# Turning the gated rows by DMA instead of on TensorE, with new call orders in the scan part of a two-layer Mamba2 and MoE kernel

## The chip, the cores and the metric

The kernel runs on one core of a Trainium2 chip, in one launch. The metric is device time in microseconds (us); the times shown are medians of several runs. The engines are TensorE (PE in the rows; PEld is its weight load), VectorE (DVE), ScalarE (ACT), GpSimd (POOL) and SyncE (SP), which only issues DMAs. They run at the same time and are held together by semaphores.

## The reference

Two Mamba2 layers run over 8 sequences of 512 tokens with 256 features, each with a layer norm ahead and a residual behind; then comes a mixture of 8 experts, of which each token takes two, and a last norm. What matters here is the end of one Mamba2 layer:

```python
y = y + Dp[None, None, :, None] * xh
y = y.reshape(b, l, D_INNER)
y = y * jax.nn.silu(z)
y = y * jax.lax.rsqrt(jnp.mean(y * y, -1, keepdims=True) + EPS) * rms_w
return y @ out_w.T
```

D_INNER is 512: 8 heads of 64. The gated product `y * silu(z)` is called g below. The last product contracts over the 512 features, so TensorE needs g with the features on the partitions, while it is made with tokens on the partitions. Something must transpose it.

## The kernel before

One pair of sequence and layer is a **unit**: 16 units, u = 0 to 15, each of four **chunks** of 128 tokens (c[0] to c[3]; c[4] is chunk 0 of the next unit). `schedule()` runs a prologue, the first unit, eight plain units (u = 1 to 8), six routed units (u = 9 to 14, which also route the finished tokens of a sequence to the experts), the final unit and an epilogue; the expert tiles come behind, from about 750 us on. Each engine has the order of its calls written out by hand in functions named `first`, `plain`, `routed` and `final`; each call waits on semaphores for what it needs, and an engine that waits holds all its later calls back. A unit works on two things at once: the scan of its own chunks, and the projections and convolution of unit u + 1.

TensorE's calls in a unit are: fills of two PSUM banks called pa (`dt`, `c4`, `c0` to `c3` for the convolution, `z0` to `z3` for the gate, `ln0`, `ln1` for transposes of the normalised input, in routed units also `t0`, `t1`, `lg`, `rk`); and per chunk `chunk_a` (four transposes of xs into the bank pt), `chunk_cb`, `chunk_s`, `chunk_z` (state products), `chunk_y` (16 matmuls, output py) and `chunk_d` (the out projection, 12 f16 matmuls into pm). `steps` makes cumulative sums of the decay rates of the next unit in pm, `turn_b` transposes B.

The way of g, per chunk, before: GpSimd's `gated` multiplies y and silu(z) in f32 (L2657). TensorE's `chunk_c` (L853) transposes it in four pieces into the bank pt, which `chunk_a` uses too; the table `USES` says whose turn it is. ScalarE's `chunk_c` (L1257) evicts pt as f16, scaled, into `gT[:, kq, 0]`; VectorE's `g_low` (L1678) makes the rest, f32 less f16, as a second f16 in `gT[:, kq, 1]`, and frees pt. TensorE's `chunk_d` (L871) multiplies both halves with the out weights. ScalarE's `squares` takes the mean square of g.

ScalarE also runs `softplus`, the first tap of each convolution (`conv_first`, L1209), the silus (`conv_silu` L1218 and following, `z_silu`), and `steps`, two exponentials of the cumulative sums, which raise `ex_ready`. Exponentials and silus are in different tables, and ScalarE loads a table when it changes (ACT_TABLE_LOAD).

SyncE has one loop over the units. Per plain unit it loads the residual (`hres`, 512 KB), stores the normalised rows of the last unit (`h`, 512 KB, after VectorE's `end_b`), stores the steps of the next unit (`step_rows`, 16 KB, after `ex_ready`) and waits until they have landed, spreads them to all partitions (`spread_steps`, L525, four times 512 KB, each after the scan of the chunk that used the buffer), stores `hx`, clears a piece of the answer (u = 2 to 11), and loads the rows for the norm of unit u + 3 (`hln`): seven or eight transfers of 512 KB a unit. All go through one hardware queue.

## Time and profile before

| | us |
|---|---|
| median of 3 runs | 1392.45 (1391.49 to 1394.0) |
| the profiled execution | 1394.54 |
| its span in the profile | 1392.5 |
| scan part, first to final unit | about 50 to 750 of the span |
| plain unit, mean of eight | 40.70 |
| routed unit, typical | 45.14 |

The profile is one execution; start times count from the start of its span. TensorE's mean granted clock over the span is 0.966 of its full 2.4 GHz. A wait row names what released the waiting engine, not whether the wait matters: on an engine that is not the longest it costs nothing by itself.

### The profile page before, as it was taken

Reading aid. Unit: us, or ns where it says so; the run is one execution under the profiler, and the core shown is the slowest. Engines: PE = TensorE matmul, PEld = TensorE weight load, DVE = VectorE, ACT = ScalarE, POOL = GpSimd, SP = SyncE. Lnnn points to the kernel's source line nnn. Section 1 sums busy time; section 2 is a strip of 40 time slices with the busy share of each in tenths; the row PEclk is TensorE's granted clock in tenths of the full one; section 3 lists DMA queues with packets and bytes.
Section 4 is the critical chain, followed back from the end, with each engine's and each line's share of the span. In section 5 each row is a group of like instructions: output and inputs, shape, how many; then the busy total and the mean of one; then the engine's idle time right before and its main releaser. Section 6 shows DMA issues by size and latency. Waiting matters only on the chain. (4 is left out here: it accounts for less than half of the span.)

```text
span 1392.5 us, 40595 instructions
## 1 busy us (share of the span) xinstructions
PE 1247.2 (90%) x13192; PEld 1024.2 (74%) x13193; DVE 1142.9 (82%) x2632; ACT 796.4 (57%) x1863; POOL 786.2 (56%) x743
## 2 busy tenths in 40 slices
PE   4889999999999999899977899999999999999980
PEld 2456666666666676676666789999999999999980
DVE  4889999999999999899986797869677967696656
ACT  5666666667666767576745434544545454445446
POOL 3467676677767787678776170707052707070771
PEclk9899999999999999899986999999999999999995
DMA  6213332334442323232224624232415241412554
GB/s 217 78 35 122 129 98 84 115 120 136 137 133 88 112 62 127 84 103 68 96 103 121 172 68 118 79 114 68 117 45 143 59 123 45 143 42 59 149 145 155
DMA packets 120721, 146.63 MB, mean 105 GB/s; under 512 B 47745, under 2 KB 103553, under 8 KB 120513
## 3 DMA queue, kind: packets, MB, share of 16 engines
q1 hardware_dynamic: 109504, 102.15, 24.5%
q0 software_dynamic: 10848, 42.32, 9.9%
q10 hardware_dynamic: 288, 1.19, 0.2%
q8 instruction: 39, 0.64, 0.2%
q14 instruction: 42, 0.34, 0.1%
HBM read 98.83 MB, written 37.47 MB: 98 GB/s over the span
## 5 line engine op out<-in xcount | busy, mean ns | idle before, releaser
L1111 PE MATMUL pe<-arena 128*128 128x128 f16 x3408 | 216.8, 221 | 25.7 <-issue 15.1
L1111 PEld LDWEIGHTS pe<-arena 128*128 128x128 f16 x3408 | 200.2, 99 | 33.0 <-issue 29.9
L1111 PE MATMUL pa<-arena 128*128 128x128 f16 x3408 | 215.3, 220 | 2.1 <-issue 1.1
L1111 PEld LDWEIGHTS pa<-arena 128*128 128x128 f16 x3408 | 197.9, 98 | 2.6 <-issue 1.3
L1136 PE MATMUL py<-arena 128*128 (+1 forms) x1704 | 197.6, 273 | 2.1 <-DVE arena L2363 2.1
L1572 ACT ACTIVATE arena<-pe,arena 128x128 f32<-128x128 f32 x568 | 161.2, 370 | 57.3 <-PE pe L1111 57.0
L1705 DVE SCALAR_TENSOR_TENSOR arena<-pa,arena 128x511 f32<-128x511 f32 (+2 forms) x240 | 178.7, 745 | 11.3 <-ACT arena L1209 5.2
L1136 PEld LDWEIGHTS py<-arena 128*128 128x128 f16 x1704 | 163.5, 98 | 20.3 <-issue 2.6
L1744 DVE TENSOR_TENSOR_SCAN arena<-arena,pe 128x512 f32<-128x512 f32 x128 | 148.7, 1203 | 3.2 <-issue 1.8
L2557 POOL TENSOR_SCALAR arena<-arena 128x1536 f16<-128x1536 f32 (+2 forms) x35 | 45.1, 1288 | 167.6 <-DVE arena L2363 152.5
L833 PEld LDWEIGHTS py<-arena 128*128 128x128 f32 x1024 | 124.2, 197 | 17.9 <-issue 9.1
L833 PE MATMUL py<-arena 128*128 128x64 f32 x1024 | 129.5, 281 | 1.5 <-DVE arena L1752 1.0
L686 PE MATMUL pa<-arena 128*128 128x512 f16 x480 | 120.9, 393 | 9.6 <-DVE arena L1705 9.5
L2657 POOL TENSOR_TENSOR arena<-arena 128x512 f32<-128x512 f32 x64 | 88.5, 1383 | 66.5 <-DVE arena L1771 66.4
L2315 DVE SCALAR_TENSOR_TENSOR pm<-pa,arena 128x128 f32<-128x128 f32 x284 | 80.3, 350 | 52.5 <-ACT arena L1572 48.7
L1578 ACT ACTIVATE arena<-pm 128x512 f16<-128x512 f32 x71 | 42.4, 597 | 131.0 <-DVE pm L2315 131.0
L2315 DVE SCALAR_TENSOR_TENSOR pz<-pa,arena 128x128 f32<-128x128 f32 x284 | 80.3, 351 | 32.9 <-ACT arena L1572 32.0
L871 PE MATMUL pm<-arena 128*128 128x256 f16 x768 | 100.2, 283 | 7.8 <-DVE arena L1678 7.1
L1578 ACT ACTIVATE arena<-pz 128x512 f16<-128x512 f32 x71 | 42.4, 597 | 111.6 <-DVE pz L2315 111.6
L694 PE MATMUL pa<-arena 128*128 128x512 f16 x384 | 95.0, 390 | 3.4 <-ACT arena L1198 2.0
L871 PEld LDWEIGHTS pm<-arena 128*128 128x128 f16 x768 | 76.6, 102 | 25.6 <-DVE arena L1678 10.2
L2847 POOL DMA_INDIRECT arena<-answer,arena x64 | 61.2, 956 | 54.6 <-issue 54.6
(306 smaller groups left out, 2535.8 us busy)
## 6 DMA issues: line engine op xcount, KB each, us to landing
arena<-step_rows SPq DMA_DIRECT2D x64, 512.0 KB, 6.0
arena<-in_w_exp POOLq DMA_DIRECT2D x32, 768.0 KB, 4.9
arena<-queue SPq DMA_DIRECT2D x74, 129.5 KB
answer<-arena SPq DMA_DIRECT2D x71, 128.0 KB, 1.7
arena<-in_x SPq DMA_DIRECT2D x16, 512.0 KB, 6.5
answer<-zeros SPq DMA_DIRECT2D x10, 512.0 KB, 4.8
arena<-h SPq DMA_DIRECT2D x9, 512.0 KB, 6.1
h<-arena SPq DMA_DIRECT2D x8, 512.0 KB, 3.0
```

What stands on the lines that cost most here:

```text
L686: ins = pe.matmul(bank[:, :], win[:, l, b, d, OX + c * P:OX + (c + 1) * P], uT[:, vq, a, d, :], start=(n == 0), stop=(n == len(passes) - 1))
L694: ins = pe.matmul(bank[:, :], uT[:, vq, a, d, k * P:(k + 1) * P], win[:, l, b, d, 0:DI], start=(n == 0), stop=(n == len(passes) - 1))
L833: ins = pe.matmul(py[:, h * HD:(h + 1) * HD], mix[:, kq, h, :], dtx[:, kq, h, :], start=True, stop=True)
L871: ins = pe.matmul(OUT, gT[:, c.kq, a, t, :], wout[:, c.layer, b, t, :], start=(n == 0), stop=(n == len(passes) - 1))
L1111: ins = pe.matmul(bank[:, f * P:(f + 1) * P], w_split[:, p, hl, d * 2 * FF + col:d * 2 * FF + col + P], x_hl[:, r, x, d * P:(d + 1) * P], ...
L1136: ins = pe.matmul(py[:, 0:D], a[:, b, f, :], part(p, hl, W1N + f * D, D), start=(half == 0 and n == 0), stop=(half == 1 and n == len(passe ...
L1572: ins = e.activation(sg[:, half, f, :], GATE[half][:, f * P:(f + 1) * P], ACT.Silu, bias=b1a[:, bass.ds(ex_, 1), ff], scale=1.0 / S1)
L1578: e.activation(acth[:, r, 4 * half:4 * half + 4].rearrange("p f t -> p (f t)"), GLU[half][:, :], ACT.Copy).then_inc(hi_done[half], 1)
L1705: ins = dve.scalar_tensor_tensor(acc[:, mq, s:T], pa[bank][:, 0:T - s], cw[:, l, ct, TAPS - 1 - s:TAPS - s], acc[:, mq, s:T], ALU.mult, AL ...
L1744: dve.tensor_tensor_scan(flat[:, h * T:(h + 1) * T], step_b[:, c.k, h * T:(h + 1) * T], IDENT4[:, :], 0.0, ALU.mult, ALU.add).then_inc(sca ...
L2315: ins = dve.scalar_tensor_tensor(GLU[half][:, f * P:(f + 1) * P], VALUE[half][:, f * P:(f + 1) * P], b1v[:, bass.ds(ex_, 1), ff], sg[:, ha ...
L2657: pool.tensor_tensor(g[:, kq], y2[:, kq], zs[:, c.q, k].rearrange("p (h d) -> p h d", h=NH), ALU.mult).then_inc(g_ready, 1)
```

## The change

g no longer passes TensorE and PSUM. ScalarE's new `g_high` copies it from SBUF to f16 in `g_hl[:, kq, 0]`; `g_low`, moved from VectorE to GpSimd in units 0 to 14 (VectorE keeps it in unit 15), makes the rest in `g_hl[:, kq, 1]` and raises `gl_ready`; SyncE's new `turn_g` issues one DMA transpose of both halves, 128 x 1024 f16 (256 KB), into gT, and `chunk_d` waits for that. The scale SG moves into the copy of xs (the squares are scaled back). With `chunk_c` gone, pt belongs to `chunk_a` alone and `USES` goes. `chunk_d` of chunk 3 moves into the next unit (`Chunk(st, -1)`). SyncE's loop is replaced by an order for each kind of unit, and the orders of all other engines are rewritten; `log_table`, the load of the table for exp and log, is its own call ahead of `softplus`.

```diff
@@ -512,6 +509,14 @@
                 row = DUMMY + (2 + s) * P
                 sp.dma_start(queue[row:row + P, :], zeros[:, :]).then_inc(stored[s], 16)
 
+            def turn_g(u, k):
+
+                n = NK * u + k
+                sp.wait_ge(gl_ready, n + 1)
+                at_least(sp, out_full, n - 1)
+                sp.dma_start_transpose(gT[:, k % 2].rearrange("p a c t -> p (a c) t"),
+                                       g_hl[:, k % 2].rearrange("p a n -> p (a n)")).then_inc(g_turned[k % 2], 16)
+
             def store_steps(v):
 
                 sp.wait_ge(ex_ready, v + 1)
...
+            def plain_unit(u):
+
+                turn_g(u, 0)
+                store_steps(u + 1)
+                if u + 3 <= MAMBA_UNITS:
+                    load_hln(u + 3)
+                clear(u)
+                spread_steps(u + 1, 0)
+                turn_g(u, 1)
+                load_hres(u)
+                store_h(u)
+                spread_steps(u + 1, 1)
+                spread_steps(u + 1, 2)
+                turn_g(u, 2)
+                spread_steps(u + 1, 3)
+                turn_g(u, 3)
+                store_hx(u)
+
+            def routed_unit(u):
+
+                turn_g(u, 0)
+                store_steps(u + 1)
+                spread_steps(u + 1, 0)
+                spread_steps(u + 1, 1)
+                if u + 3 <= MAMBA_UNITS:
+                    load_hln(u + 3)
+                clear(u)
+                spread_steps(u + 1, 2)
+                turn_g(u, 1)
+                spread_steps(u + 1, 3)
+                turn_g(u, 2)
+                load_hres(u)
+                turn_g(u, 3)
+
+            first_unit(0)
+            for u in range(1, NB + 1):
+                plain_unit(u)
...
-            def chunk_c(c):
-
-                pe.wait_ge(g_ready, c.n + 1)
-                pe.wait_ge(pt_free, c.use("o"))
-                gk = g[:, c.kq].rearrange("p h d -> p (h d)")
-                for t in range(NCT):
-                    ins = pe.transpose(pt[:, t * P:(t + 1) * P], gk[:, t * P:(t + 1) * P], ident[:, :])
-                ins.then_inc(pt_full, 1)
-
             def chunk_d(c):
 
-                pe.wait_ge(pt_free, c.use("o") + 1)
+                pe.wait_ge(g_turned[c.kq], c.turned())
                 at_least(pe, out_free, c.n)
                 if c.st.first and c.k == 0:
...
+                if c.k != 1:
+                    at_least(e, xw_ready, 3 * c.u + {0: 0, 2: 1, 3: 2}[c.k])
+                e.activation(xs[:, kq].rearrange("p h d -> p (h d)"), pt[:, :], ACT.Copy,
+                             scale=SG).then_inc(pt_free, 1)
+
+            def g_high(c):
                 kq = c.kq
-                e.wait_ge(pt_full, c.use("o") + 1)
-                e.activation(gT[:, kq, 0].rearrange("p c t -> p (c t)"), pt[:, :], ACT.Copy, scale=SG).then_inc(gh_ready, 1)
+                e.wait_ge(g_ready, c.n + 1)
+                at_least(e, g_turned[kq], c.turned() - 16)
+                e.activation(g_hl[:, kq, 0], g[:, kq].rearrange("p h d -> p (h d)"), ACT.Copy).then_inc(gh_ready, 1)
 
             def squares(c):
...
@@ -1675,9 +1727,8 @@
             def g_low(c):
 
                 dve.wait_ge(gh_ready, c.n + 1)
-                dve.scalar_tensor_tensor(gT[:, c.kq, 1].rearrange("p c t -> p (c t)"), pt[:, :], SG,
-                                         gT[:, c.kq, 0].rearrange("p c t -> p (c t)"), ALU.mult,
-                                         ALU.subtract).then_inc(pt_free, 1)
+                dve.tensor_tensor(g_hl[:, c.kq, 1], g[:, c.kq].rearrange("p h d -> p (h d)"), g_hl[:, c.kq, 0],
+                                  ALU.subtract).then_inc(gl_ready, 1)
 
             def dt_first(st):
                 l, v = st.next_layer, st.u + 1
...
+            def g_low(c):
+
+                pool.wait_ge(gh_ready, c.n + 1)
+                pool.tensor_tensor(g_hl[:, c.kq, 1], g[:, c.kq].rearrange("p h d -> p (h d)"), g_hl[:, c.kq, 0],
+                                   ALU.subtract).then_inc(gl_ready, 1)
 
```

SyncE in plain unit 7 before: L550 residual, L553 h, L518 steps stored, L525 spreads, L559 hx, L562 clear, L485 norm rows.

```order
L550 DMA arena<-hx 128x4x256
L553 DMA h<-arena 128x4x256
L518 DMA step_rows<-arena 32x128
L525 DMA arena<-step_rows 128x1024
L559 DMA hx<-arena 128x4x256
L562 DMA answer<-zeros 128x4x256
L485 DMA arena<-h 128x4x256
L525 DMA arena<-step_rows 128x1024 x3
```

SyncE in a plain unit after: L517 is `turn_g` for chunks 1, 2 and 3, L523 the store of the steps, L482 norm rows, L573 clear, L530 spreads, L555 residual, L561 h, L567 hx.

```order
L523 DMA step_rows<-arena 32x128
L482 DMA arena<-h 128x4x256
L573 DMA answer<-zeros 128x4x256
L530 DMA arena<-step_rows 128x1024
L517 DMA_TRANSPOSE arena<-arena 128x8x128
L555 DMA arena<-in_x 128x4x256
L561 DMA h<-arena 128x4x256
L530 DMA arena<-step_rows 128x1024 x2
L517 DMA_TRANSPOSE arena<-arena 128x8x128
L530 DMA arena<-step_rows 128x1024
L517 DMA_TRANSPOSE arena<-arena 128x8x128
L567 DMA hx<-arena 128x4x256
```

The transposes stand between the 512 KB transfers; the one for chunk 2 has eight issues between it and the store of the steps, and the h store moves from ahead of that store to behind it.

TensorE at the end of a plain unit before: L666 `ln0`, L853 `chunk_c`, L820 `chunk_z`, L833 `chunk_y`, L780 `chunk_a`, L871 `chunk_d`, L792 `chunk_cb`, L694 `z3`.

```order
L666 MATMUL pa<-ident,arena 128x128 x4
L853 MATMUL pt<-ident,arena 128x128 x4
L820 MATMUL pz<-arena 128x256 x2
L833 MATMUL py<-arena 128x64 x8
L780 MATMUL pt<-ident,arena 128x128 x4
L666 MATMUL pa<-ident,arena 128x128 x4
L871 MATMUL pm<-arena 128x256 x12
L853 MATMUL pt<-ident,arena 128x128 x4
L792 MATMUL pe<-arena 128x128
L694 MATMUL pa<-arena 128x512 x6
L871 MATMUL pm<-arena 128x256 x12
```

TensorE at the same place after: L846 `chunk_a`, L879 `turn_b`, L732 `ln0` and `ln1`, L858 `chunk_cb`, L899 `chunk_y`, L928 `chunk_d` of chunks 1 and 2, L760 `z3`.

```order
L846 MATMUL pt<-ident,arena 128x128 x4
L879 MATMUL pm<-ident,arena 128x64 x4
L732 MATMUL pa<-ident,arena 128x128 x4
L858 MATMUL pe<-arena 128x128
L899 MATMUL py<-arena 128x64 x8
L732 MATMUL pa<-ident,arena 128x128 x4
L928 MATMUL pm<-arena 128x256 x12
L760 MATMUL pa<-arena 128x512 x6
L928 MATMUL pm<-arena 128x256 x12
```

Where the last call was `chunk_d` of chunk 3, it is now that of chunk 2, and nothing but the next unit's calls stands behind it.

ScalarE around the step exponentials (L1241, L1242) in a plain unit before: L1257 is the eviction of g, L1220 to L1222 the silu of c4, L1209 the first tap of c1.

```order
L1257 ACTIVATE arena<-pt 128x512
L1241 ACTIVATE arena<-pm 32x127
L1242 ACTIVATE arena<-pm 128x80
L1220 ACT_TABLE_LOAD
L1220 ACTIVATE arena<-arena 64x512
L1221 ACTIVATE arena<-arena 64x512
L1222 ACTIVATE arena<-arena 64x512
L1209 ACTIVATE arena<-pa,arena 128x512
```

ScalarE around them (L1284, L1285) after: L1250 is the first tap of c2 and c3, L1305 `g_high`, L1259 a conv silu, L1311 `squares`, L1268 a z silu.

```order
L1250 ACTIVATE arena<-pa,arena 128x512
L1305 ACTIVATE arena<-arena 128x512
L1259 ACTIVATE arena<-arena 128x512
L1311 ACTIVATE arena<-arena 128x512
L1250 ACTIVATE arena<-pa,arena 128x512
L1284 ACT_TABLE_LOAD
L1284 ACTIVATE arena<-pm 32x127
L1285 ACTIVATE arena<-pm 128x80
L1259 ACT_TABLE_LOAD
L1259 ACTIVATE arena<-arena 128x512
L1268 ACTIVATE arena<-pa 128x512
```

The exponentials have moved from ahead of the first silu to between silus, behind the first tap of c3, with a table load on each side.

## Rows read from the trace of the kernel before

**Rows 1.** The page's first part: engine, busy us, share of the span, instructions

```profile
PE 1247.2 (90%) x13192; PEld 1024.2 (74%) x13193; DVE 1142.9 (82%) x2632; ACT 796.4 (57%) x1863; POOL 786.2 (56%) x743
```

**Rows 2.** Busy time by unit (window, us, busy us of each engine, clock, DMA share, GB/s)

```profile
97.04:137.60 40.56, 38.44 (x277) 26.80 (x275) 37.62 (x60) 27.02 (x55) 27.97 (x27) 1.00 0.34 105
...
381.39:422.64 41.25, 38.94 (x280) 27.00 (x277) 38.75 (x61) 26.90 (x54) 28.74 (x29) 1.00 0.37 116
...
512.44:557.58 45.14, 41.95 (x309) 30.30 (x308) 41.63 (x109) 31.66 (x64) 36.08 (x37) 1.00 0.33 107
557.58:608.68 51.10, 46.25 (x309) 33.29 (x308) 44.60 (x110) 31.48 (x64) 36.01 (x37) 0.90 0.26 83
```

**Rows 3.** Groups by line, 0 to 800 us: busy us, mean ns; idle

```profile
L1209 ACT ACTIVATE arena<-pa,arena 128x512 f32<-128x512 f32 x80 | 61.7, 773 | 22.9 <-PE pa L686 22.3
...
L1678 DVE SCALAR_TENSOR_TENSOR arena<-pt,arena 128x512 f16<-128x512 f32 x64 | 43.6, 682 | 8.3 <-ACT arena L1257 8.0
...
L2572 POOL TENSOR_TENSOR arena<-arena 128x512 f16<-128x512 f32 x34 | 39.7, 1187 | 6.2 <-ACT arena L1198 6.1
...
L1218 ACT ACTIVATE arena<-arena 128x512 f32<-128x512 f32 x64 | 40.0, 626 | 23.9 <-DVE arena L1705 23.6
...
L1220 ACT ACT_TABLE_LOAD x16 | 20.5, 1283 | 0.3
```

**Rows 4.** Groups of waits, 90 to 700 us: total us, times, longest

```profile
PE pt L853 <- POOL arena L2657: 13.7, 23, 2.6
...
PE pm L871 <- DVE arena L1678: 7.1, 7, 1.9
```

**Rows 5.** Stretches of 3 us in the unit of 51.10 us, columns as rows 2

```profile
572.00:575.00 3.00, 3.00 (x10) 1.52 (x10) 2.45 (x11) 1.61 (x3) 1.17 (x2) 0.50 0.65 170
575.00:578.00 3.00, 3.00 (x16) 2.14 (x15) 1.82 (x2) 0.02 (x1) 1.00 (x1) 0.55 0.98 350
```

**Rows 6.** TensorE's timeline: start, us, instructions, [idle time before them and its releaser]

```profile
91.48 0.66 PE L853 MATMUL pt<-ident,arena 128*128 128x128 f32 x4 [2.27 <-POOL arena L2657]
91.97 1.46 PE L694 MATMUL pa<-arena 128*128 128x512 f16 x6
...
362.52 0.66 PE L853 MATMUL pt<-ident,arena 128*128 128x128 f32 x4
363.02 1.46 PE L694 MATMUL pa<-arena 128*128 128x512 f16 x6
364.31 1.90 PE L833 MATMUL py<-arena 128*128 128x64 f32 x16
366.25 1.48 PE L871 MATMUL pm<-arena 128*128 128x256 f16 x12
367.57 0.60 PE L780 MATMUL pt<-ident,arena 128*128 128x128 f32 x4
...
568.40 1.11 PE L853 MATMUL pt<-ident,arena 128*128 128x128 f32 x4 [2.61 <-POOL arena L2657]
```

**Rows 7.** SyncE's timeline in one plain unit: start, us, DMAs issued

```profile
364.61 1.01 SPq L485 DMA_DIRECT2D arena<-h  x1
365.66 6.29 SPq L525 DMA_DIRECT2D arena<-step_rows  x3
372.05 0.38 SPq L550 DMA_DIRECT2D arena<-hx  x1
```

**Rows 8.** DMA issues of that unit, a routed unit, the whole: KB, us to landing

```profile
h<-arena SPq DMA_DIRECT2D x1, 512.0 KB, 3.0
...
arena<-h SPq DMA_DIRECT2D x1, 512.0 KB, 5.9
arena<-hx SPq DMA_DIRECT2D x1, 512.0 KB, 7.4
...
step_rows<-arena SPq DMA_DIRECT2D x1, 16.0 KB, 1.4
...
arena<-arena SPq DMA_TRANSPOSE x71, 2.5
```

More of the change, by code:

```diff
@@ L2741, in routed @@
[L2741 to L2768 removed]
+                g_low(c[2])
@@ new lines, in routed @@
+            def routed(st):
+                c = [Chunk(st, k) for k in range(NK + 1)]
+                x_w(c[1])
+                end(st)
+                x_d(c[1])
+                gated(c[0])
+                x_dt(c[1])
+                g_low(c[0])
+                old_state(c[1])
+                x_dt(c[2])
+                scatter_before(st, 0, 1)
+                add_xd(c[1])
+                rsqrt_x1(st)
+                x_d(c[2])
+                gated(c[1])
+                x_w(c[2])
+                scatter_before(st, 1, 2)
+                old_state(c[2])
+                scatter_before(st, 2, 3)
+                scatter_before(st, 3, 4)
+                g_low(c[1])
+                x_d(c[3])
+                add_xd(c[2])
+                scatter_before(st, 4, 5)
+                rsqrt_ln(st.u + 2)
+                scatter_before(st, 5, 6)
+                gated(c[2])
+                scatter_before(st, 6, 7)
+                x_dt(c[3])
+                g_low(c[2])
+                add_xd(c[3])
+                x_w(c[4])
+                x_dt(c[4])
+                u_low(st.u + 2, st.q, st, "ln0")
+                gated(c[3])
+                scatter_before(st, 7, 8)
+                u_low(st.u + 2, st.q, st, "ln1")
+                g_low(c[3])
+                x_d(c[4])
```

619 lines of the change are left out of this document (280 added, 339 removed).

## Prediction

> **What bounds the kernel now.** I read the share of the span first: TensorE is busy 90% of it, VectorE 82%, ScalarE and GpSimd little over half [rows 1]. A share is a mean over stages, so the second view is busy time by unit of the scan part, which is all that the change touches [rows 2]. The eight plain units run from 97.04 to 422.64 us, 40.70 us each; one has 38.4 us of TensorE and 37.6 us of VectorE: two engines a little short of full, and TensorE the longer. The 2.1 to 2.3 us in which TensorE does nothing are read from the groups of waits: for g from GpSimd ahead of the transposes of g (13.7 us between 90 and 700 us) and for the low half from VectorE ahead of the out projection (7.1 us) [rows 4]; over 14 units that is 1.5 us each, and 0.6 us is left for other causes. A routed unit is 45.14 us with 41.95 us of TensorE and 41.63 us of VectorE. One routed unit took 51.10 us [rows 2]: TensorE stood 2.61 us for g [rows 6], and then its granted clock was 0.50 (the 1.2 GHz level) and 0.55 in the stretches after [rows 5]; in that unit TensorE's busy time is 46.25 against 41.95 us, so such a fall costs 4.3 us beside the idle time that brought it. A gap of 2.27 us at 89 us was not followed by a longer matmul: the next fill of this kind takes 1.46 us as ever [rows 6]. So a gap is cheap up to some 2.3 us and dear from 2.6 us.
>
> **What the change removes.** Per chunk, the four transposes of g on TensorE, the eviction on ScalarE, and the low half on VectorE (0.68 us for one [rows 3]). By the start times in the timeline the four transposes hold TensorE 0.50 us (362.52 to 363.02 [rows 6]). Per plain unit TensorE loses 4 x 0.48 = 1.9 us and is left with 38.4 - 1.9 = 36.5; VectorE, whose instructions overlap by nearly a tenth, loses 4 x 0.6 = 2.4 and is left with 35.2. The two waits of 1.5 us go too, and so does the sharing of one PSUM bank by two kinds of transposes.
>
> **What it adds on engines.** ScalarE's new copy from SBUF is like the conv silu, 0.63 us, and stands for an eviction of the same size, so about nothing. GpSimd takes the low half: its nearest row, the same subtraction to f16, is 1.19 us [rows 3], 4.8 us more per unit. GpSimd has 28.0 us in a plain unit [rows 2], so 32.8 of 40: hidden. In a routed unit it has 36.1, so 40.9 of 45. The order of ScalarE's calls also shows a thing that the diff does not say: the step exponentials now stand behind a silu, so they get a table load ahead of them and one behind, 1.28 us each [rows 3]. Both are covered by ScalarE's idle time (27 us busy in 40 [rows 2]) except that the first lies between TensorE's cumulative sums and the store of the steps, and that is on the path that I find below.
>
> **What it adds on the DMA queue.** Four DMA transposes of 256 KB per unit, issued by SyncE into the queue that also carries seven transfers of 512 KB per unit. No row shows a transpose of this size. The kernel's own 71 of 128 KB land 2.5 us after issue; a 16 KB store alone lands after 1.4, a 512 KB one alone after 3.0 [rows 8]. So a lone 128 KB transpose has some 1.1 us of transfer, 256 KB at most 2.2; as plain bytes it would be half of (3.0 - 1.4), 0.8. I take 1.5, the middle, and keep both ends. For transfers in a row: the load issued at 364.61 landed 5.9 us later at 370.5, three spreads and the residual load followed, and the last of them, issued at 372.05, landed at 379.45 [rows 7, 8]. Four in 9.0 us is 2.25 each. The top rate in a stretch is 350 GB/s [rows 5], 1.5 us each. They land in the order of issue, each the later the longer the train ahead. I take 1.8.
>
> **Where it lands on the path.** In a plain unit the transpose for chunk 2 is issued behind the whole train, and the last product of TensorE's unit, the out projection of chunk 2, waits for it; TensorE has nothing else to do then. The train starts only when the steps of the next unit are stored and have landed, because SyncE waits for that. Counted from the start of a unit:
> - The out projection of chunk 2 comes when all other matmuls are done: it holds TensorE 1.3 us (366.25 to 367.57 [rows 6]), so at 36.5 - 1.3 = 35.2, plus 0.6 for other waits: 35.8.
> - From the fill of c3 on, TensorE has before it: five fills of 1.4, two products y of 1.9, two out projections of 1.3 [rows 6], and eight small groups, of which one is an xs transpose of 0.5; the small ones I estimate at 4.2 together by that. Sum 7.0 + 3.8 + 2.6 + 4.2 = 17.6. So c3 starts at 35.2 - 17.6 = 17.6.
> - The steps are ready after c3's fill 1.4, its first tap on ScalarE 0.77, the table load 1.28 [rows 3] and two exponentials of some 0.2 each, an estimate from the pace of ScalarE's smaller instructions: 3.8, at 21.4.
> - Store and its landing 1.4 and 0.1 of issue: 22.9. First load 3.0: 25.9. Then clear, spread 0, transpose 1, residual load, h store, spreads 1 and 2, transpose 2: 6 x 1.8 + 2 x 1.5 = 13.8. Transpose 2 lands at 39.7. The h store waits for the normalised rows of VectorE, which in the new order end with about five sixths of its calls done, at some 29; the queue reaches it at 32, so it doesn't hold.
>
> So TensorE stands 39.7 - 35.8 = 3.9 us ahead of the last product of the unit. That is over the gap of 2.61 us behind which the clock fell, at a place that recurs in each plain unit. The unit then lasts 36.5 + 0.6 + 3.9 + 4.3 = 45.3 us instead of 40.7: +4.6, in eight units +37. Slower matmuls move c3 and the train alike, so the gap doesn't close by itself.
>
> **The rest.** The first unit loses its own waits for g (the gap of 2.27 us among them [rows 6]) and its transposes, and gets fewer transfers ahead: -3. In routed units VectorE and TensorE hand the conv banks to each other, so removing 1.9 us of TensorE shortens little where VectorE's taps are late; the two table loads stand between c2's and c3's first tap, which costs 0 to 0.6. I take 0, with bounds -2 and +2 each: from the sums above a full gain would be the 2.4 us that VectorE loses. The unit of 51.10 us may lose its fall, -5.9, or another may get one. Final unit and expert tiles: 0, within 3.
>
> **Sum.** The profiled execution took 1394.5 us, 2.1 above the median of the three runs; against it, 1394.5 + 37 - 3 = 1428.5, and I say 1428. In this main case the bounds are gaps of 2.6 and 5.5 us: +3.3 and +6.2 per unit, so 1418 to 1441 from the plain units, 1412 to 1446 with the rest.
>
> **A rule weighed.** The Trainium skill (Advanced Engine Details and Errata, X-Bar Transpose) says transposing DMAs run about as fast as plain ones, some 90% of a copy. No row here has one of 256 KB, and the 2.5 us of the small ones is mostly fixed. By that rule a transpose of 256 KB costs 0.9 instead of 1.5, the train is 1.2 us shorter and the gap 2.7 us, on the edge. It bears on the second rival. VectorE: DVE Perf Modes, Rules for kernel authors, sends 128x128 transposes to TensorE where PSUM will do and to the DMA crossbar otherwise, which speaks against this change; the 0.50 us for four on TensorE against 2.5 us for one DMA agree.
>
> **Rivals.**
> - *No wait, a faster kernel (the other side).* If transfers run at the 1.5 us of the top rate and transposes at 0.8, and the table load is hidden because ScalarE is ahead, transpose 2 lands at 21.4 - 1.3 + 1.5 + 3.0 + 9.0 + 1.6 = 35.2, before TensorE comes. Then a unit is bound by TensorE at 36.5 + 0.6, with some friction 37.7: -3.0 in eight units, -24, -3 for the first: 1367; with the fall in the routed unit gone 1361. For it: 350 GB/s is seen. Against: seven landings in a row never kept that pace.
> - *A wait below the fall.* Transpose 2 lands between 36 and 38: a gap up to 2.3 us and no fall. Unit 36.5 + 0.6 + 1.5 = 38.6 to 39.5: -2 to -1.2, times eight and -3: 1375 to 1382, up to 1390 if the routed units lose a little. This decides at a landing 1.5 us before the one that I reckon.
> - *Plain units gain, routed units fall.* No wait in plain units (-24 -3), but the added table loads and GpSimd's 40.9 us open gaps over 2.6 us in the five routed units, each 4.3 plus the gap: up to +30: 1390 to 1400.
>
> **How the numbers follow.** Main case 0.54, no wait 0.15, wait below the fall 0.21, routed falls 0.10. The likeliest gives 1428. Two measurements of this kernel differ by some 0.2% without cause, 2.8 us, so faster means under 1389.7. Faster: 0.15 + 0.19 + 0.03 = 0.37. Same: 0.01 + 0.04 = 0.05. Slower: 0.54 + 0.04 = 0.58. Range: 1364 leaves out half of the first rival, 1446 the top of the main case: 1364 to 1446. The main case by itself is 1412 to 1446.
>
> **What would show it.** Right: in each plain unit TensorE's longest wait stands ahead of the last out projection, released by a DMA, 2.6 to 5.5 us, and the clock of the unit is 0.85 to 0.92; units of 44 to 47 us; transpose 2 is issued near 33 and lands near 40. Wrong: units under 40 us at clock 1.00; no waits for a DMA in the scan part; steps stored before 20 us; transposes that land 2.5 us after issue in the midst of the train, which would mean that the queue doesn't make them wait. The sum is wrong above all if the train is shorter by 1.5 us, since the 4.3 us per unit hang on it.

## The result and the profile after

The changed kernel takes 1418.62 us (median of 4, 1412.06 to 1422.66), the kernel before beside it 1393.22 (1391.49 to 1395.18). The ratio is 1.0177, 95% interval 1.0134 to 1.0221: slower by 1.8%, and inside the range. The profiled span grew by 22.4 us, from 1392.5 to 1414.9. The way there was not the one forecast, though. By stretches of the scan part (unit 14 is the sixth routed unit):

| us | before | after | difference | forecast |
|---|---|---|---|---|
| first unit | 44.9 | 46.8 | +1.9 | -3 |
| eight plain units | 325.6 | 324.6 | -1.0 | +37 |
| routed units 9 to 13 | 231.2 | 243.5 | +12.3 | 0 |
| unit 14 to the first expert matmul | 100.4 | 110.5 | +10.1 | 0 |

The page of after, engines and two groups (line, busy us and mean ns, idle time before them), against [rows 1]:

```profile
PE 1238.4 (88%) x12936; PEld 1012.7 (72%) x12937; DVE 1120.7 (79%) x2572; ACT 835.9 (59%) x1891; POOL 845.4 (60%) x803
...
L752 PE MATMUL pa<-arena 128*128 128x512 f16 x480 | 131.7, 417 | 32.3 <-DVE arena L1756 31.9
...
L928 PE MATMUL pm<-arena 128*128 128x256 f16 x768 | 110.7, 302 | 40.6 <-DMA arena<-arena 29.2
```

TensorE and VectorE are less busy than before, and the kernel is longer: the work went, and waits came, 29.2 us for the turned g (L928) and 31.9 us for VectorE's taps (L1756, the other three taps of each convolution), ahead of the conv fills (L752). Busy time by unit of after (columns as [rows 2]): plain units 1, 2, 4 and 7, then routed units 10, 11 and 13:

```profile
99.16:137.52 38.36, 35.76 (x261) 25.15 (x260) 34.95 (x58) 29.34 (x54) 32.00 (x32) 1.00 0.43 118
137.52:179.46 41.94, 37.37 (x261) 26.12 (x259) 33.77 (x56) 29.23 (x54) 32.52 (x32) 0.96 0.50 139
...
219.93:258.31 38.38, 35.76 (x262) 25.17 (x260) 33.65 (x56) 29.23 (x54) 31.22 (x31) 1.00 0.49 151
...
338.70:381.21 42.51, 38.84 (x261) 27.27 (x259) 34.33 (x56) 29.39 (x54) 31.31 (x31) 0.92 0.47 137
...
469.43:516.21 46.78, 42.11 (x294) 29.79 (x293) 39.85 (x103) 34.24 (x65) 39.33 (x40) 0.93 0.45 122
516.21:566.10 49.89, 40.96 (x293) 29.02 (x293) 44.11 (x104) 34.31 (x65) 40.67 (x41) 0.93 0.51 118
...
616.15:667.30 51.15, 42.61 (x293) 29.81 (x293) 46.16 (x106) 34.23 (x65) 40.64 (x41) 0.87 0.37 103
```

In the plain units TensorE has 35.8 us of work at the full clock, where it had 38.4; the units are as long as before because TensorE waits in them, and because its clock falls behind some of the waits. In routed units 11 and 13 VectorE is busier than before (44.1 and 46.2 against 41.6), although it lost the low halves; in unit 10 it is not (39.9). TensorE's timeline of after (start, us, instructions, [idle time before]), the waits of units 1, 2, 4, 5, 6 and 7, and those of routed unit 11:

```profile
134.67 1.48 PE L928 MATMUL pm<-arena 128*128 128x256 f16 x12 [2.46 <-DMA arena<-arena]
...
174.99 2.62 PE L928 MATMUL pm<-arena 128*128 128x256 f16 x12 [4.57 <-DMA arena<-arena]
...
255.46 1.48 PE L928 MATMUL pm<-arena 128*128 128x256 f16 x12 [2.62 <-DMA arena<-arena]
...
294.20 2.37 PE L928 MATMUL pm<-arena 128*128 128x256 f16 x12 [2.83 <-DMA arena<-arena]
...
334.45 1.69 PE L928 MATMUL pm<-arena 128*128 128x256 f16 x12 [2.87 <-DMA arena<-arena]
...
378.37 1.48 PE L928 MATMUL pm<-arena 128*128 128x256 f16 x12 [3.03 <-DMA arena<-arena]
...
533.79 2.74 PE L752 MATMUL pa<-arena 128*128 128x512 f16 x6 [5.25 <-DVE arena L1756]
...
539.27 1.47 PE L928 MATMUL pm<-arena 128*128 128x256 f16 x12 [1.92 <-ACT arena L1285]
```

The wait that was forecast is there, ahead of the out projection of chunk 2 and released by a DMA, in each of the eight plain units: 2.46, 4.57, 2.98, 2.62, 2.83, 2.87, 3.03 and 3.31 us. In each routed unit TensorE waits for the taps of c0 ahead of the fill of c2, 2.45 and 2.55 us in units 9 and 10, 5.2 us in 11 to 14, and then again for the step exponentials (L1285).

Below, a turn is one `turn_g`, the DMA transpose of one chunk's g; turn 2 is that of chunk 2. Plain unit 6 starts at 298.67. SyncE's timeline in it (start, us of issue):

```profile
318.18 0.32 SPq L523 DMA_DIRECT2D step_rows<-arena  x1
319.59 0.38 SPq L482 DMA_DIRECT2D arena<-h  x1
...
321.17 2.40 SPq L517 DMA_TRANSPOSE arena<-arena  x1
...
325.14 2.45 SPq L530 DMA_DIRECT2D arena<-step_rows  x2
327.69 1.97 SPq L517 DMA_TRANSPOSE arena<-arena  x1
```

Its DMA issues (KB each, median us to landing):

```profile
arena<-h SPq DMA_DIRECT2D x1, 512.0 KB, 4.3
...
arena<-arena SPq DMA_TRANSPOSE x2, 6.5
step_rows<-arena SPq DMA_DIRECT2D x1, 16.0 KB, 1.4
```

The transpose for chunk 2 was issued at 327.69 and landed 6.7 us later, at 334.4, just as the matmul at 334.45 begins; four transfers of 512 KB issued before it had not landed when it was issued. The one for chunk 0, with nothing ahead of it, landed 3.0 us after its issue.

In the first unit ScalarE's copy of g of chunk 3 holds the z silu behind it, and TensorE waits 5.11 us for that. In the last unit TensorE waits 3.40 us for the turn of unit 14's chunk 3.

### The profile page after: what moved, and what is told of

It is laid out like the page before. It is cut to its first block and busy times, and to the rows that moved or that the text cites. A ratio compares the mean times of both kernels' runs of the same rounds, so it can differ in the third digit from the quotient of the medians.

```text
span 1414.9 us, 40194 instructions
## 1 busy us (share of the span) xinstructions
PE 1238.4 (88%) x12936; PEld 1012.7 (72%) x12937; DVE 1120.7 (79%) x2572; ACT 835.9 (59%) x1891; POOL 845.4 (60%) x803
## 5 line engine op out<-in xcount | busy, mean ns | idle before, releaser
L1152 PEld LDWEIGHTS pa<-arena 128*128 128x128 f16 x3408 | 198.7, 99 | 2.0 <-DVE pm L2354 2.0
L1756 DVE SCALAR_TENSOR_TENSOR arena<-pa,arena 128x511 f32<-128x511 f32 (+2 forms) x240 | 178.1, 745 | 13.5 <-ACT arena L1250 7.8
L1795 DVE TENSOR_TENSOR_SCAN arena<-arena,pe 128x512 f32<-128x512 f32 x128 | 148.7, 1203 | 17.9 <-DMA arena<-step_rows 17.6
L752 PE MATMUL pa<-arena 128*128 128x512 f16 x480 | 131.7, 417 | 32.3 <-DVE arena L1756 31.9
L2596 POOL TENSOR_SCALAR arena<-arena 128x1536 f16<-128x1536 f32 (+2 forms) x35 | 44.9, 1284 | 171.0 <-DVE arena L2402 153.5
L928 PE MATMUL pm<-arena 128*128 128x256 f16 x768 | 110.7, 302 | 40.6 <-DMA arena<-arena 29.2
L899 PE MATMUL py<-arena 128*128 128x64 f32 x1024 | 130.7, 283 | 2.0 <-issue 1.1
L899 PEld LDWEIGHTS py<-arena 128*128 128x128 f32 x1024 | 124.8, 198 | 9.3 <-issue 5.2
L928 PEld LDWEIGHTS pm<-arena 128*128 128x128 f16 x768 | 79.6, 107 | 69.8 <-DMA arena<-arena 33.7
L752 PEld LDWEIGHTS pa<-arena 128*128 128x128 f16 x480 | 46.5, 105 | 90.8 <-DVE arena L1756 37.3
L1250 ACT ACTIVATE arena<-pa,arena 128x512 f32<-128x512 f32 x80 | 62.0, 775 | 71.1 <-PE pa L752 70.6
L2694 POOL TENSOR_TENSOR arena<-arena 128x512 f32<-128x512 f32 x64 | 82.5, 1289 | 26.8 <-DVE arena L1822 26.7
```

What stands on the lines that cost most here:

```text
L752: ins = pe.matmul(bank[:, :], win[:, l, b, d, OX + c * P:OX + (c + 1) * P], uT[:, vq, a, d, :], start=(n == 0), stop=(n == len(passes) - 1))
L899: ins = pe.matmul(py[:, h * HD:(h + 1) * HD], mix[:, kq, h, :], dtx[:, kq, h, :], start=True, stop=True)
L928: ins = pe.matmul(OUT, gT[:, c.kq, a, t, :], wout[:, c.layer, b, t, :], start=(n == 0), stop=(n == len(passes) - 1))
L1152: ins = pe.matmul(bank[:, f * P:(f + 1) * P], w_split[:, p, hl, d * 2 * FF + col:d * 2 * FF + col + P], x_hl[:, r, x, d * P:(d + 1) * P], ...
L1250: e.activation(acc[:, mq], pa[bank][:, :], ACT.Identity, scale=cw[:, l, ct, TAPS - 1:TAPS], bias=cb[:, l, ct:ct + 1]).then_inc(acc_init, 1)
L1756: ins = dve.scalar_tensor_tensor(acc[:, mq, s:T], pa[bank][:, 0:T - s], cw[:, l, ct, TAPS - 1 - s:TAPS - s], acc[:, mq, s:T], ALU.mult, AL ...
```

## The experiments

Each is the changed kernel with the edit shown. Sums are of the same stretches as in the table above, from one profiled execution each. The plain units of the changed kernel and of the three runs that edit only routed units are the same code and take 324.6, 328.5, 331.9 and 327.6 us: a few us in one stretch are not yet an effect.

**The queue of the plain units** (324.6 us in eight). SyncE's load of the residual and store of h move behind turn 2 and the last spread, so two transfers of 512 KB fewer stand ahead of turn 2.

```diff
                 turn_g(u, 1)
-                load_hres(u)
-                store_h(u)
                 spread_steps(u + 1, 1)
                 spread_steps(u + 1, 2)
                 turn_g(u, 2)
                 spread_steps(u + 1, 3)
+                load_hres(u)
+                store_h(u)
```

> Edit: in plain units SyncE issues the residual load and the h store behind the transpose of chunk 2 and the last spread instead of ahead of them; all else as in the changed kernel. Theory Q (that transpose lands late because of the 512 KB transfers ahead of it in the queue): it lands two transfers, 3 to 3.6 us, earlier; TensorE's wait of 2.5 to 4.6 us ahead of the last out projection goes or falls under 0.8; no fall of the clock in plain units; plain units about 37 to 38.5 instead of 40.6 us, 16 to 28 us faster than the changed kernel (1391 to 1403). Rival G (it is late because GpSimd makes the low half late, the issue waits for that): issue and landing move by less than 1 us, the wait stays over 2 us, time within 5 us of the changed kernel. Rival V (VectorE becomes the bound): the wait goes, but units stay over 39.5 us.

Measured: 1393.71 us, ratio 1.0017 (1.0001 to 1.0032). Plain units of this run (columns as before):

```profile
174.03:209.91 35.88, 35.67 (x262) 25.20 (x260) 33.89 (x57) 29.32 (x54) 31.75 (x32) 1.00 0.53 151
...
286.09:324.20 38.11, 35.76 (x262) 25.15 (x260) 34.92 (x58) 29.24 (x54) 32.01 (x32) 1.00 0.59 154
```

The first has no wait for a turn, so that TensorE is busy in all but 0.2 us of it; the second still has one of 2.35 us, unit 7 one of 1.89, the other six none over 0.9. Eight units take 301.8 instead of 324.6 us, and the kernel is 25 us shorter, as theory Q expected; the clock still falls in units 1 and 4 (0.96), without such a wait. That the queue ahead of turn 2 cost the plain units their gain is shown. The mean, 37.7, is that of the first rival, "no wait".

**The routed units, one edit at a time** (243.5 us in five). First: VectorE's statistics for the norm move from the head of the unit behind the taps of c3.

```diff
-                ln_stats(st.u + 2, st.h + 1, st.q)
...
                 taps(st, "c3", ch1)
                 ch1.close()
                 next_state(c[2])
+                ln_stats(st.u + 2, st.h + 1, st.q)
```

> Edit: in routed units VectorE's norm statistics stand behind the taps of c3, as in the kernel before, instead of first; all else as in the changed kernel. Theory A (the tiny VectorE instructions at the head of a routed unit are held up by GpSimd's run of instructions there: 2.98 us instead of 0.17, and the taps of c0 come late, so TensorE waits 5.25 us for the bank of c2): the tiny instruction is back at 0.17 to 0.2 us, TensorE's wait ahead of c2 falls by 3 us or more, routed units from about 50 to 46 us, the kernel 15 to 25 us faster than the changed kernel (1394 to 1404). Rival B (the wait ahead of c2 comes of ScalarE's table loads or of the taps' own order): the wait ahead of c2 stays within 1 us of 5.25 and the time within 5 us of the changed kernel.

Measured: 1411.4 us, 1.0141 (1.0107 to 1.0175). The tiny instruction is back at 0.17 us in every unit. The wait for the taps is 2.4 to 2.6 us in every routed unit, where it was 5.2 in most; in unit 11:

```profile
536.57 2.70 PE L752 MATMUL pa<-arena 128*128 128x512 f16 x6 [2.55 <-DVE arena L1756]
```

Five units take 238.5 (-5.0), and unit 14 to the first expert matmul 105.8 (-4.7). That is half of the wait, and 7 us of the kernel where theory A expected 15 to 25.

Second: ScalarE's step exponentials move ahead of the silu of c4.

```diff
                 chunk_a(c[3])
+                steps(st)
                 conv_silu(st, "c4")
                 conv_first(st, "c1")
                 conv_silu(st, "c0")
                 conv_first(st, "c2")
-                steps(st)
```

> Edit: in routed units ScalarE's step exponentials stand ahead of the first silu, so the two extra table loads go; all else as in the changed kernel. If the table load on the way from the sums to the out projection of chunk 0 is a cause of its own (TensorE waits 1.6 to 2.0 us there in each routed unit): that wait goes, and the step rows are stored some 10 us earlier; 1.5 to 3 us less in each of five or six units, 8 to 18 us faster than the changed kernel. If that wait is only what the late c2 leaves behind: the wait goes but the unit keeps its length, within 4 us of the changed kernel.

Measured: 1438.18 us, 1.0335 (1.0271 to 1.04); five units 256.1. The wait of the out projection for the exponentials is gone, but ScalarE now stands for TensorE's cumulative sums and holds the first tap of c1 back. The five units lose 12.6 us where a gain was expected: the cure costs more than the wait.

Third: the first tap (ScalarE) and the other taps (VectorE) of c0 go ahead of the end of the finished rows (ScalarE's `end_scale`, VectorE's `end_add`).

```diff
+                conv_first(st, "c0")
                 end_scale(st)
                 g_high(c[0])
-                conv_first(st, "c0")
...
                 dt_last(st, ch1)
+                taps(st, "c0", ch1)
                 end_add(st)
                 chunk_b1(c[1])
                 ch3 = s3_stats(st)
-                taps(st, "c0", ch1)
```

> The changed kernel with the taps of c0 early in routed units alone. Under theory C the wait ahead of c2 shrinks by the 3.9 us of the calls that now stand behind, from 5.25 to 1 to 2 us, below the length at which the clock fell, and the routed units lose 3 to 5 us each: 1395 to 1405. If the hold-up by GpSimd at the head of the unit is needed for it to go, the wait stays over 2.5 us and the time within 6 us of the changed kernel.

Measured: 1421.2 us, 1.021 (1.0181 to 1.0239). The fill of c2 no longer waits, the out projection of chunk 0 waits 2.5 to 4.1 us for the exponentials instead of 1.6 to 2.0; five units 235.7 (-7.8), while the plain units (whose code is untouched) and the last stretch are 3.0 and 2.4 us longer, and the kernel is not faster: 1395 to 1405 was expected.

**Edits together.** With the queue mended: the statistics late as well; those and the exponentials early; the statistics late and c0 early; those and the exponentials early.

> Norm statistics late in routed units and the transpose of chunk 2 ahead of the residual load and the h store in plain units; the step exponentials stay where the changed kernel has them. Moving the exponentials cost 20 us alone. If that is a loss of its own in the routed units (the silu of c4 waits for the sums and the first tap of c1 behind it), this kernel is faster than the one with all three edits (1386) by 5 to 15 us: 1371 to 1381. If the loss was the changed kernel's spread of clock falls in plain units, the two are the same within 4 us.

Measured: 1387.25 us, 0.9953 (0.9936 to 0.997); five units 240.4. Waits of 2.5 us for the taps (3.6 in unit 9) and 1.7 for the exponentials stay, and both products behind them run at the halved rate (2.7 us instead of 1.46).

> The three edits together (norm statistics late and step exponentials early in routed units, transpose of chunk 2 ahead of the residual load and the h store in plain units). If the three causes are separate, the gains add: 1418 less 20, 10 and 20, about 1368, which would be under the kernel before by 25 us. If they share what they save, it is no better than the best single one by more than 10 us.

Measured: 1386.32 us, 0.9981 (0.9947 to 1.0014); five units 241.7. No better than without the early exponentials, and far from the 1368 of separate gains; why they cost 20 us alone and nothing here is open.

> As the kernel with two edits (norm statistics late, transpose of chunk 2 early), and in routed units VectorE's taps of c0 stand ahead of the residual add, the first gate product and the statistics of the routed rows, with ScalarE's first tap of c0 moved ahead to match. Theory C (what is left of TensorE's wait ahead of c2, 2.45 to 2.56 us in each routed unit, comes of VectorE's calls ahead of the taps of c0, and the fall of the clock behind it costs some 4 us more): the wait goes or is under 1 us, no fall of the clock there, routed units 43 to 45 us instead of 46.7 to 49, 15 to 25 us less than the kernel with two edits. Rival D (the routed unit is bound by VectorE's sum, 42 to 43 us, and the wait only shifts): the wait moves to another place and the units stay within 1 us.

Measured: 1388.52 us, 0.9963 (0.9945 to 0.9981); five units 240.7. The wait for the taps is gone and comes back at the exponentials, as rival D expected, and the units stay at 48 us. TensorE's timeline of this run:

```profile
561.92 2.72 PE L928 MATMUL pm<-arena 128*128 128x256 f16 x12 [4.07 <-ACT arena L1285]
```

> As the kernel with c0 early (1388.5), and in routed units the step exponentials ahead of the first silu on ScalarE, so that no extra table loads are left there. Theory S (with c0 early, TensorE's wait in a routed unit has moved to the out projection of chunk 0, 4.07 us, because its PSUM bank is read by the exponentials, which stand behind two silus, a first tap and a table load on ScalarE): that wait goes or is under 1 us, the clock stays up, routed units 43 to 45 us instead of 47 to 49, 15 to 25 us less: 1364 to 1374. The edit cost 20 us alone, where the sums came later than the silu's place; here they come within 1 us of it. If the edit costs for another reason, this kernel is slower than 1388.

Measured: 1403.35 us, 1.0068 (1.0045 to 1.0091); five units 253.9. Now neither of the two waits is there; the fill of c3 waits, and the transposes of the finished rows behind it:

```profile
567.67 1.47 PE L752 MATMUL pa<-arena 128*128 128x512 f16 x6 [3.51 <-DVE arena L1756]
...
572.45 0.73 PE L775 MATMUL pa<-ident,arena 128*128 128x128 f32 x4 [2.44 <-DVE arena L1756]
```

**The routed units with the conv chain first.** Queue mended, statistics late, the two edits at the ends (next heading), and in routed units the taps of c0 and c1 ahead of VectorE's sum of the rows, ScalarE's copies of g and scaling of rows later, the out projection of chunk 0 behind the fill of c3 and a state product. The diff has VectorE's calls.

```diff
                 dt_last(st, ch1)
-                end_add(st)
+                taps(st, "c0", ch1)
                 chunk_b1(c[1])
+                taps(st, "c1", ch1)
+                end_add(st)
                 ch3 = s3_stats(st)
-                taps(st, "c0", ch1)
                 chunk_b2(c[1])
-                taps(st, "c1", ch1)
```

> Plain units and ends as in the former; norm statistics late; in routed units the whole chain of the convolution first: ScalarE makes the first taps of c0 and c1 with the silu of c4 between them ahead of g, xs and the residual scale, VectorE the taps of c0 and c1 ahead of the residual add, the row statistics and the second gate product, TensorE the out projection of chunk 0 behind the fill of c3 and the state product. Theory H (the routed unit is held by hand-overs between TensorE's two banks, ScalarE's first taps and VectorE's taps, so that undoing one wait shows the next: ahead of c2, of the out projection of chunk 0, of c3): all three waits are under 1.5 us at once, the clock stays up, routed units 43 to 45.5 us, 1365 to 1378 for the kernel. Rival D (VectorE's sum bounds the unit): units stay at 47 to 48 us and the waits come back elsewhere, 1383 to 1392.

Measured: 1400.0 us, 1.0063 (1.0041 to 1.0085); five units 250.2. The wait for the taps is 1 us, and another is there, ahead of a state product that waits for VectorE's state update (L1829), so that neither theory's units (43 to 45.5, 47 to 48) came, but 50 us:

```profile
568.16 1.83 PE L886 MATMUL pz<-arena 128*128 128x256 f32 x4 [4.41 <-DVE arena L1829]
```

**The two ends.** On top of the version with c0 and the exponentials early: in the first unit ScalarE's copy of g of chunk 3 behind a z silu and the evictions of the normalised input, in the last the out projection of unit 14's chunk 3 four calls later (the diff has TensorE's call first).

```diff
-                chunk_d(Chunk(st, -1))
...
+                chunk_d(Chunk(st, -1))
...
-                g_high(c[3])
...
+                g_high(c[3])
```

> As the former, and two waits at the ends: in the first unit ScalarE's copy of g of chunk 3 stands behind the evictions of the normalised input instead of ahead of them (TensorE waits 5.11 us there), in the final unit TensorE's out projection of the last unit's chunk 3 stands four small groups later (it waits 3.4 us for its transpose). If these waits are on the path: 4 to 8 us less than the former. If other waits take their place: within 2 us.

Measured: 1399.36 us, 1.0048 (1.0034 to 1.0062), 4 us below the version without, though the intervals overlap. Unit 14 and the last take 105.6 instead of 110.0, and the wait of 3.4 us is gone. In the first unit the wait of 5.1 us is gone and another has come, ahead of the next chunk's products:

```profile
95.70 0.79 PE L858 MATMUL pe<-arena 64*128 64x128 f32 x2 [4.68 <-DVE arena L1803]
```

The unit is 0.8 us shorter (46.5) and the one behind it, at a granted clock of 0.90, 1.7 us longer: that edit only shifted the wait.

> Transpose of chunk 2 early in plain units, taps of c0 early in routed units (norm statistics stay first, as in the changed kernel), and the two edits at the ends. If the savings seen one by one add (plain units 23 us; five routed units with c0 early 243.5 to 235.7 us; 4 us at the ends): 1380 to 1387, faster than the kernel before by 0.4 to 1.0%. If the ends' edits only shift waits, as the steps' edit did: 1387 to 1394.

This has the queue mended, c0 early and the ends. Measured: 1383.62 us, 0.9921 (0.9897 to 0.9944): 0.8% faster than the kernel before, inside the 1380 to 1387 expected if the savings add, and the best that was found. Plain units 302.9, routed 235.5, last 105.5. A plain and a routed unit:

```profile
325.68:362.70 37.02, 35.66 (x261) 25.13 (x259) 34.63 (x62) 29.30 (x54) 32.07 (x32) 1.00 0.61 156
...
541.67:588.79 47.12, 41.08 (x293) 29.38 (x293) 44.04 (x107) 34.37 (x65) 40.74 (x41) 0.96 0.37 112
```

**Order or mechanism in routed units.** The best version, with the routed calls of TensorE, ScalarE, VectorE and GpSimd put back into the order of before as far as it names them; g's halves and turns stay, and so does the late out projection of chunk 3. Of the diff, which touches some 60 calls, one move on TensorE and one on ScalarE:

```diff
+                chunk_d(c[1])
...
-                chunk_d(c[1])
...
+                steps(st)
                 conv_silu(st, "c4")
...
-                steps(st)
```

> The version with the late turn-2 neighbours of the plain units (the two reads of h and of the residual behind turn 2 and s3), with the first unit's and the last unit's two moves, and with the routed units' calls on TensorE, ScalarE, VectorE and GpSimd put back into the order of before; only the halves of g, the turns, and the last product moved behind them stay of the change there. It tells apart where the routed units' loss lies. Theory order: the loss came from the new order of the routed units' calls (the third fill behind the taps of c0, d0 behind the step exponentials); with the old order the five routed units sum to 229 to 236 us as before (231), and the kernel takes 1370 to 1383 us. Theory mechanism: the loss comes from what the split of g itself brings (GpSimd's added half beside VectorE, ScalarE's table loads, the turn that lands late); the routed units then stay at 240 us or more whatever the order, and the kernel takes 1386 us or more.

Measured: 1412.85 us, 1.0141 (1.0115 to 1.0167); plain units 296.9, routed 266.1 (48.6 us for unit 9, 54 for each of the others). TensorE's timeline in routed unit 11:

```profile
520.98 1.47 PE L752 MATMUL pa<-arena 128*128 128x512 f16 x6 [1.20 <-DVE arena L1756]
...
531.58 2.74 PE L928 MATMUL pm<-arena 128*128 128x256 f16 x12 [3.29 <-DMA arena<-arena]
534.12 2.77 PE L760 MATMUL pa<-arena 128*128 128x512 f16 x6
```

and SyncE's:

```profile
528.48 1.24 SPq L517 DMA_TRANSPOSE arena<-arena  x1
```

The wait for the taps is as short as before, 1.20 us, so the long one is a matter of the new order. But the out projection of chunk 1, at its old place, now stands 3.29 us for a turn that was issued at 528.48 and took 3.1 us to land, and it and the fill behind it run at half rate. By its numbers the run sides with the theory of the mechanism (266 against 240 or more): in this order there is no room for the longer way of g. It does not prove it. GpSimd's low half stood behind other work of GpSimd for 7 us after ScalarE's copy was ready, more than the 3.29 us of the wait; a better place for it, and the orders in between, were not tried.

## Why the prediction was right, and where it was not

**Right: what the plain units wait for.** Turn 2 behind the train holds the unit's last out projection, in all eight units, and the experiment on the queue shows that it cost the gain. Step by step for unit 6, from its start:

| step | forecast | measured |
|---|---|---|
| fill of c3 | 17.6 | 15.4 |
| exponentials ready, after c3 | 3.8 | 4.1 |
| steps landed | 22.9 | 20.9 |
| train, from there to turn 2's landing | 16.8 | 14.8 |
| turn 2 landed | 39.7 | 35.7 |
| TensorE comes to the product | 35.8 | 32.9 |
| wait | 3.9 | 2.9 |

Of the signs that the prediction named, the wait and its releaser came; units of 44 to 47 us, a clock of 0.85 to 0.92 and a landing near 40 did not.

ScalarE's timeline shows the forecast steps around the exponentials, the table load included:

```profile
315.68 0.78 ACT L1250 ACTIVATE arena<-pa,arena 128x512 f32<-128x512 f32 x1 [0.37 <-PE pa L752]
316.47 1.28 ACT L1284 ACT_TABLE_LOAD   x1
317.77 0.27 ACT L1284 ACTIVATE arena<-pm 32x127 f32<-32x127 f32 x1
317.94 0.21 ACT L1285 ACTIVATE arena<-pm 128x80 f32<-128x80 f32 x1
```

In the train the first load landed after 4.3 us and not 3.0; the six other transfers of 512 KB came 1.46 us apart on the mean (0.9 to 1.9; forecast 1.8), and the two transposes 0.88 and 0.85 us behind their neighbours (forecast 1.5). The rule of the Trainium skill that was weighed (Advanced Engine Details and Errata, X-Bar Transpose) gave 0.9 as an estimate: the trace agrees.

**Mis-sized: the price of a clock fall in a plain unit, and what was removed.** The forecast took 4.3 us in each unit, from a routed unit in [rows 2]. In the plain units of after the clock fell behind five of the eight waits. A plain unit without a fall has 35.76 us of TensorE (37.65 in unit 8, which has more to do). Behind the waits of 4.57, 2.98, 2.83 and 3.31 us the product itself ran near the halved rate (2.62, 2.19, 2.37 and 2.62 us instead of 1.48) and little after it, which cost 1.6 us each. Behind 2.87 us the product took 1.69, and then TensorE ran at half rate into unit 7 (columns as [rows 2]):

```profile
335.60:345.80 10.20, 10.20 (x62) 7.11 (x60) 5.20 (x13) 3.06 (x5) 4.22 (x5) 0.50 0.29 79
```

This one cost 1.4 us in unit 6 and 3.1 in unit 7, 4.5 in all: about the forecast price, paid once. After 2.46, 2.62 and 3.03 the product ran at 1.48 and the clock stayed. So "dear from 2.6 us" is wrong as well: 3.03 was free and 2.83 was not. And the transposes took 0.67 us of TensorE's busy time each four (38.44 less 35.76 over four chunks), the duration in [rows 6], not the 0.50 between two starts. Worked out per unit, against the forecast of 45.3: wait 3.1 instead of 3.9 on the mean, fall 1.4 instead of 4.3, work 0.7 less, other waits 0.6 less. That is 5.0 us less, 40.3; the mean is 40.6. The +37 of the sum was -1.0: the wait that was forecast ate the gain of the plain units, but did not make them longer than before.

**Wrong: "hidden" for GpSimd's low half in routed units.** The busy time was right (forecast 40.9, measured 40.7), and so was ScalarE's. But the prediction asked only if GpSimd has the time, not whom it holds. VectorE's timeline at the head of routed unit 11 of after:

```profile
514.52 2.98 DVE L1719 TENSOR_SCALAR arena<-arena 128x4 f32<-128x4 f32 x1 [0.23 <-DVE arena L1715]
517.42 0.16 DVE L1720 TENSOR_SCALAR arena<-arena 128x4 f32<-128x4 f32 x1
...
520.52 1.26 DVE L1741 SCALAR_TENSOR_TENSOR arena<-arena 128x32 f32<-128x32 f32 x1
521.71 2.30 DVE L1756 SCALAR_TENSOR_TENSOR arena<-pa,arena 128x511 f32<-128x511 f32 x3
...
525.05 1.14 DVE L1746 SCALAR_TENSOR_TENSOR arena<-arena 128x32 f32<-128x32 f32 x1
```

and GpSimd's (L2700 is `g_low`):

```profile
514.33 1.15 POOL L2700 TENSOR_TENSOR arena<-arena 128x512 f16<-128x512 f32 x1
515.44 1.03 POOL L2675 TENSOR_TENSOR arena<-arena 128x512 f32<-128x512 f32 x1
516.44 1.03 POOL L2668 TENSOR_TENSOR arena<-arena 128x512 f32<-128x512 f32 x1
...
520.47 1.27 POOL L2694 TENSOR_TENSOR arena<-arena 128x512 f32<-128x512 f32 x1 [0.57 <-DVE arena L1822]
...
524.99 1.16 POOL L2700 TENSOR_TENSOR arena<-arena 128x512 f16<-128x512 f32 x1 [2.26 <-ACT arena L1305]
```

An instruction of 4 elements a row takes 2.98 us instead of 0.17 and ends with the third of GpSimd's in a row, at 517.5; L1741 and L1746 (0.2 us elsewhere) end with the GpSimd instruction beside them. The taps (L1756), which read PSUM, keep their 0.75 us each. Groups of VectorE in the five routed units of after:

```profile
L1719 DVE TENSOR_SCALAR arena<-arena 128x4 f32<-128x4 f32 x5 | 10.7, 2136 | 0.6 <-DVE arena L1715 0.5
...
L1779 DVE TENSOR_TENSOR arena<-arena 128x1024 f32<-128x1024 f32 x5 | 8.8, 1756 | 0.5 <-ACT arena L1326 0.5
```

L1719 alone holds 9.9 us more than its work, L1779 2.6 (before: 1248 ns), L1741 and L1746 another 5.7: 3.6 us a unit, more than the 2.4 that VectorE was relieved of. The Trainium skill has the rule (SBUF — State Buffer, Who interferes with whom): a VectorE instruction with two inputs in SBUF and a GpSimd instruction that reads SBUF exclude each other, as do a VectorE copy, cast or tensor_scalar in a two-port mode and GpSimd, and the later one waits for the earlier to end. The trace agrees for L1741 and L1746; that L1719 ran in such a mode no row shows, and it stood until the third GpSimd instruction ended. This rule should have been weighed.

The holds are one part. In the five routed units 80 transposes of g went from TensorE, 13.4 us by the 0.67 above, but its busy time fell only from 213.8 to 209.7, at a mean granted clock of 0.90 instead of 0.98: the falls behind the new waits cost some 9 us more than the one fall before, an estimate from these figures. TensorE's idle time grew from 17.4 to 33.8 us. The prediction took 0 for a routed unit, with bounds of 2 us, and at most one fall in all.

**What that settles, and what not.** The held instruction and its 2.3 us of statistics stand ahead of the taps that TensorE waits for; moved away together, they take half of the wait with them (the first routed experiment, which doesn't split the two). But neither the holds nor ScalarE's table loads set the length of the units by themselves. Five routed units (us; VectorE's, ScalarE's and TensorE's busy time; TensorE's granted clock):

| version | length | VectorE | ScalarE | TensorE | clock |
|---|---|---|---|---|---|
| before | 231.2 | 214.4 | 158.4 | 213.8 | 0.98 |
| after | 243.5 | 215.7 | 171.3 | 209.7 | 0.90 |
| statistics late | 238.5 | 201.1 | 172.6 | 209.8 | 0.93 |
| best version | 235.5 | 214.7 | 172.0 | 205.5 | 0.96 |
| old order | 266.1 | 204.5 | 158.7 | 221.7 | 0.92 |

With the statistics late the holds of L1719, L1741, L1746 and L1779 are all gone and the units are still longer than before; the best version keeps most of the holds and is the shortest of the changed ones; the old order has few holds and no added table loads and is the longest. TensorE's idle time tells more (17.4, 33.8, 28.6, 30.1 and 44.4 us in this order): the waits are what counts. With the taps early their wait is gone, and the five units gain 8 us. But in each further step the wait came back somewhere else, at the exponentials (4.07), at c3 (3.51), at the state product (4.41), at the turn (3.29). No version brought the routed units under the 231.2 us of before, in which one unit of 51.1 is counted. The longer way of g is what all the changed versions have in common, and so is GpSimd's added load (191 to 195 us in the five units against 174). That these are the cause is argued from the rows and not shown: no run kept the low half on VectorE in the routed units, and the cause there stays in part open.

**Wrong: zero at the ends.** The first unit was to gain 3 us and lost 1.9; undoing its wait of 5.11 us for ScalarE only brought one of 4.68 for VectorE. Unit 14 and the last lost 10.1. Of these 6.9 lie ahead of the end of unit 14's last z fill, in a routed unit with the same wait of 5.25 us (47.8 us instead of 40.9; 43.5 with the statistics late). Moving one product past its turn, in the final unit, gave 4.4 back; the rest was not traced.

So that the time was right is mostly luck: a plain loss that was forecast 38 us too large stood against 27 us of loss that was not forecast at all (first unit 4.9, routed 12.3, last 10.1). That the kernel became slower at all comes from these three stretches, which the sum had at -3, 0 and 0. The rival "no wait" is what the plain units become when two transfers move behind the turn; the kernel is then the rival "plain units gain, routed units fall", at 1393.7 us inside its 1390 to 1400.

## What to carry to other kernels

When an operation moves from TensorE to a DMA, reckon the latency from the last operand to the landing (here 3.0 us alone, 6.7 behind four transfers of 512 KB that had not landed), find the one consumer that comes last, and give the transfer a place in the queue ahead of all that nobody waits for soon: the place of two lines in one queue was worth some 25 us. When work goes to an engine that has time, ask also which instructions of its neighbour it will hold, and for how long, at the place in the order where it will run; then ask if anything on the path waits for them, since here moving the held instructions away gave 5.0 us of 243.5. A clock fall has no one price (4.3 us forecast; 1.6 four times and 4.5 once in the plain units), and a sum can be right through two errors of opposite sign: check it by stretches.

## What the runs showed of the hardware

- A VectorE instruction of 0.17 us stood 2.98 us beside three GpSimd instructions that follow each other: it did not get in between them.
- A DMA transpose of 256 KB landed 0.85 to 0.9 us behind its neighbour in the train of unit 6 and 3.0 to 3.1 us after its issue alone, against 2.5 for the kernel's own of 128 KB [rows 8]; its issue held SyncE 1.23 us alone and 2.40 and 1.97 in that train.
- TensorE stood 3.03 us in one plain unit and its next product ran at full rate; in another 2.83 us were followed by the halved rate, and 2.87 us in a third by 10 us of it.
